# Gated cross-attention and ternary FFN: bank use, layer order and row-wise finish of the last block's FFN

### What does this kernel compute?

```python
x = x + tanh(g_xattn[0]) * attention(layernorm(x), ctx, Wq, Wk, Wv, Wo, bo)   # causal, 16 heads of 16
n = layernorm(x)
h = silu((n @ w1_w.T) * w1_s) * ((n @ w2_w.T) * w2_s)      # 256 -> 1024
h = gelu((h @ h1_w.T) * h1_s, approximate=False)           # 1024 -> 1024
h = gelu((h @ h2_w.T) * h2_s, approximate=False)           # 1024 -> 1024
return x + tanh(g_ffn[0]) * ((h @ w3_w.T) * w3_s)          # 1024 -> 256
```

### What does the change do?

For block 31, the last, the step list is a new one, `LAST`. In it FFN output tiles take all eight PSUM banks in turn, with waits of their own before a bank is written. L2 and L3 begin with input tiles 0 to 5 of output tiles 0, 1 and 2, and then take input tiles 6 and 7 of each of the three; the other output tiles run as before. L4 makes one row per bank: input tiles 0 to 5 of row 0, the same of row 1, then input tiles 6 and 7 of row 0, then of row 1. Scaling and residual addition are both made by VectorE, one row at a time, and each row is stored by a DMA of its own. The other blocks keep their list and banks.

```diff
--- before.py
+++ after.py
@@ -51,6 +51,14 @@
     kr.1+ X2.0 to.1 sy o.1 s.0+ n2.1 w3.3 a3.7 m.0+ x2.0 qr.0+ qr.1+ i.0+ X2.1 x2.1 rx+ e.0+ L4.2 y.0 z.0 z.1
     L4.3 s.1+ m.1+ lr+
 """)
+LAST = steps("""
+    L1.0 mv a1.0 L1.1 g.0 f.0 a1.1 L1.2 h.0 a1.2 g.1 f.1 l.0 L1.3 h.1 a1.3 g.2 f.2 l.1 sy L1.4 h.2 a1.4 g.3 f.3 l.2
+    L1.5 h.3 a1.5 g.4 f.4 l.3 L1.6 h.4 a1.6 g.5 f.5 l.4 L1.7 h.5 a1.7 g.6 f.6 l.5 h.6 g.7 f.7 l.6 h.7 l.7
+    L2.0 b2.0 L2.1 b2.1 a2.0 L2.2 b2.2 a2.1 w2.0 L2.3 b2.3 a2.2 w2.1 L2.4 b2.4 a2.3 w2.2 L2.5 b2.5 a2.4 w2.3
+    L2.6 b2.6 a2.5 w2.4 L2.7 b2.7 a2.6 w2.5 a2.7 w2.6 w2.7
+    L3.0 b3.0 L3.1 b3.1 a3.0 L3.2 b3.2 a3.1 w3.0 L3.3 b3.3 a3.2 L3.4 b3.4 a3.3 w3.1 L3.5 b3.5 a3.4 L3.6 b3.6 a3.5
+    w3.2 L3.7 b3.7 a3.6 a3.7 w3.3 L4.0 L4.1 L4.2 y.0 z.0 L4.3 y.1 z.1
+""")
 MISC_WORK = ("To", "O", "X2", "Q", "K", "V")
 HEAD_WORK = ("Q", "K", "V")
 SBANKS, MBANKS, PVBANKS = 2, 2, 1
@@ -88,6 +96,7 @@
     HALF = P // 2
     LOG_SCALE = math.log(32768.0)
     PAIR = 8
+    FIRST_TILES = 3
 
     with ExitStack() as ctx:
         def sb(name, shape, dt=F32):
@@ -177,6 +186,7 @@
         work = [bank(f"work{i}") for i in range(MBANKS)]
         pv = [bank(f"pv{i}") for i in range(PVBANKS)]
         ffn = [bank("ffn0"), bank("ffn1"), bank("ffn2")]
+        all_banks = s_bank + pv + work + ffn
 
 
         attn_w_in = sem("attn_w_in")
@@ -253,7 +263,12 @@
 
 
         def table(n):
-            return PROLOGUE if isinstance(n, int) and n == 0 else ORDER
+            if isinstance(n, int) and n in (0, BLOCKS):
+                return PROLOGUE if n == 0 else LAST
+            return ORDER
+
+        def is_last(j):
+            return isinstance(j, int) and j == BLOCKS - 1
 
         def step_bank(kind, k=0):
             return [step[:2] for step in MISC_STEPS].index((kind, k)) % MBANKS
@@ -282,11 +297,14 @@
         assert FFN_USES % 3 == 0
         L2_USE, L3_USE, L4_USE = KF, 2 * KF, 3 * KF + 1
 
-        def ffn_bank(u):
-            return u % 3
+        def ffn_bank(j, u):
+            return all_banks[u % KF] if is_last(j) else ffn[u % 3]
 
         def before_ffn(eng, j, u):
 
+            if is_last(j):
+                before_last_ffn(eng, j, u)
+                return
             u -= 3
             if u < 0:
                 if isinstance(j, int) and j == 0:
@@ -301,6 +319,24 @@
             else:
                 unused = 3 if u >= 3 * KF else 0
                 wait(eng, l3_sum, KF * j + (u - unused - L3_USE + 1))
+
+        def before_last_ffn(eng, j, u):
+
+            if u < SBANKS:
+                wait(eng, masked_ready, NQ * BLOCKS - SBANKS + u + 1)
+            elif u == SBANKS:
+                wait(eng, head_sum_ready, NQ // 2 * BLOCKS)
+            elif u < SBANKS + 1 + MBANKS:
+                wait(eng, x2lo_ready, ROWS * BLOCKS)
+            elif u < KF:
+                wait(eng, l3_sum, KF * j)
+                wait(eng, y_scaled, j)
+            elif u < L2_USE + KF:
+                wait(eng, l1_full, KF * j + (u - L2_USE + 1))
+            elif u < L3_USE + KF:
+                wait(eng, l2_sum, KF * j + (u - L3_USE + 1))
+            else:
+                wait(eng, l3_sum, KF * j + (u - L3_USE - KF + 1))
 
 
         @block.sync
@@ -426,8 +462,10 @@
                 body(n)
             body(BLOCKS - 1, next_head=False)
             body(BLOCKS, attn=False, next_head=False)
-            store(BLOCKS - 1)
-            sp.wait_ge(y_stored, 16 * BLOCKS)
+            for b in range(ROWS):
+                hold(y_ready, ROWS * (BLOCKS - 1) + b + 1)
+                sp.dma_start(out[(BLOCKS - 1) * ROWS + b], y[:, b]).then_inc(y_stored, 16)
+            sp.wait_ge(y_stored, 16 * (BLOCKS + ROWS - 1))
 
 
         @block.gpsimd
@@ -528,7 +566,7 @@
                         wait(pool, var2_ready, blk * ROWS + k + 1)
                         pool.tensor_tensor(rstd2[:, k:k + 1], var_eps2[:, k:k + 1], minus_half[:, 0:1], ALU.pow)\
                             .then_inc(rstd2_ready, 1)
-                    if kind == "z" and ffn_on:
+                    if kind == "z" and ffn_on and not is_last(j):
 
                         wait(pool, y_scaled, j + 1)
                         wait(pool, x1_moved, 16 * (j + 1))
@@ -643,19 +681,19 @@
 
                 f = full[:, m % 4]
                 wait(dve, tanh_ready, j * KF + m + 1)
-                dve.scalar_tensor_tensor(f, f, 1.0, ffn[ffn_bank(m)][:, 0:TOK], ALU.add, ALU.mult)\
+                dve.scalar_tensor_tensor(f, f, 1.0, ffn_bank(j, m)[:, 0:TOK], ALU.add, ALU.mult)\
                     .then_inc(silu_ready, 1)
 
             def l1_product(j, m):
 
                 f = full[:, m % 4]
                 wait(dve, silu_ready, j * KF + m + 1)
-                dve.scalar_tensor_tensor(f, ffn[ffn_bank(m)][:, TOK:2 * TOK], half_s12[:, m:m + 1], f,
+                dve.scalar_tensor_tensor(f, ffn_bank(j, m)[:, TOK:2 * TOK], half_s12[:, m:m + 1], f,
                                          ALU.mult, ALU.mult).then_inc(l1_full, 1)
 
             def sums(j, m, first_use, ready, done):
 
-                src = ffn[ffn_bank(first_use + m)]
+                src = ffn_bank(j, first_use + m)
                 wait(dve, ready, j * KF + m + 1)
                 dve.tensor_reduce(full[:, m % 4], src[:].rearrange("p (a t) -> p t a", a=2), AX_X, ALU.add).then_inc(done, 1)
 
@@ -720,13 +758,23 @@
                         sums(j, k, L3_USE, l3_ready, l3_sum)
                     if kind == "w3" and ffn_on:
                         lows(j, k, l3_hi, ha_hi, ha_lo, l3_lo)
-                    if kind == "y" and ffn_on:
+                    if kind == "y" and ffn_on and is_last(j):
+                        wait(dve, l4_ready, j + k + 1)
+                        wait(dve, y_stored, 16 * j)
+                        dve.tensor_tensor(y[:, k], ffn_bank(j, L3_USE + KF + k)[:, 0:E], s3_tg[:], ALU.mult)\
+                            .then_inc(y_scaled, 1)
+                    if kind == "y" and ffn_on and not is_last(j):
                         wait(dve, l4_ready, j + 1)
 
                         wait(dve, y_stored, 16 * j)
-                        dve.tensor_tensor(y[:], ffn[ffn_bank(L4_USE)][:].rearrange("p (b e) -> p b e", b=ROWS),
+                        dve.tensor_tensor(y[:], ffn_bank(j, L4_USE)[:].rearrange("p (b e) -> p b e", b=ROWS),
                                           s3_tg[:].unsqueeze(1).broadcast_to([P, ROWS, E]), ALU.mult)\
                             .then_inc(y_scaled, 1)
+                    if kind == "z" and ffn_on and is_last(j):
+
+                        wait(dve, y_scaled, j + k + 1)
+                        wait(dve, x1_moved, 16 * (j + 1))
+                        dve.tensor_tensor(y[:, k], y[:, k], x1_prev[:, k], ALU.add).then_inc(y_ready, 1)
                     if kind == "o" and here:
                         use = step_bank("O", k)
                         wait(dve, o_ready, blk * ROWS + k + 1)
@@ -854,14 +902,14 @@
                             wait(act, l4_ready, j)
                         act.activation(ha_hi[:, k], full[:, k % 4], ACT.Copy).then_inc(l1_hi, 1)
                     if kind == "a1" and ffn_on:
-                        use = ffn_bank(k)
+                        use = ffn_bank(j, k)
                         wait(act, l1_ready, j * KF + k + 1)
 
                         if k < 4:
                             wait(act, l3_lo, PAIRS * j)
                         else:
                             wait(act, l1_lo, j * KF + (k - 3))
-                        act.activation(full[:, k % 4], ffn[use][:, 0:TOK], ACT.Tanh, scale=half_s1[:, k:k + 1])\
+                        act.activation(full[:, k % 4], use[:, 0:TOK], ACT.Tanh, scale=half_s1[:, k:k + 1])\
                             .then_inc(tanh_ready, 1)
                     if kind == "W" and weights:
                         round_chunk(k)
@@ -1007,25 +1055,59 @@
                         here = next_head if ahead else attn
                         if kind == "L1" and ffn_on:
 
-                            use = ffn_bank(k)
+                            use = ffn_bank(j, k)
                             before_ffn(pe, j, k)
                             if k == 0:
                                 wait(pe, x2lo_ready, ROWS * j + ROWS)
-                            hidden(ffn[use][:, 0:TOK], W1_AT, KE, k, x2T_hi, x2T_lo, F)
-                            hidden(ffn[use][:, TOK:2 * TOK], W2_AT, KE, k, x2T_hi, x2T_lo, F).then_inc(l1_ready, 1)
+                            hidden(use[:, 0:TOK], W1_AT, KE, k, x2T_hi, x2T_lo, F)
+                            hidden(use[:, TOK:2 * TOK], W2_AT, KE, k, x2T_hi, x2T_lo, F).then_inc(l1_ready, 1)
                         if kind in ("L2", "L3") and ffn_on:
                             first_use, at, h, ready, split = {
                                 "L2": (L2_USE, H1_AT, ha, l2_ready, tile_split(l1_lo)),
                                 "L3": (L3_USE, H2_AT, hb, l3_ready, tile_split(l2_lo))}[kind]
-                            use = ffn_bank(first_use + k)
```

(49 more changed lines are left out.)

### Where does the old version spend its time?

The page is one execution under the profiler, slowest core; times in us unless marked ns, Lnnn a source line. Parts: engine busy times, 40 slices in busy tenths (PEclk is TensorE's granted clock), DMA queues, the critical chain, the costliest instruction groups (busy, mean ns, idle before and its releaser), DMA issues.

```text
span 1780.2 us, 39563 instructions
## 1 busy us (share of the span) xinstructions
PE 1717.8 (96%) x11078; PEld 1473.0 (83%) x11078; DVE 1316.9 (74%) x2771; ACT 1313.5 (74%) x3022; POOL 1093.8 (61%) x1647
## 2 busy tenths in 40 slices
PE   4599999999999999999999999999999999999998
PEld 3488888888888888888888888888888888888886
DVE  4877777777777777777777777777777777777764
ACT  3677777777777778777778777777777778777774
POOL 3567556567656567656667656656755656765652
PEclk7699999999999999999999999999999999999999
DMA  8544444544444544444544444554444444444420
GB/s 291 198 115 119 124 136 136 141 120 116 124 130 136 141 129 113 118 133 132 147 132 114 114 133 133 143 142 112 120 125 136 136 141 117 118 121 132 118 60 7
DMA packets 362523, 229.29 MB, mean 129 GB/s; under 512 B 274688, under 2 KB 332288, under 8 KB 360960
## 3 DMA queue, kind: packets, MB, share of 16 engines
q1 hardware_dynamic: 360336, 217.14, 43.9%
q10 hardware_dynamic: 2160, 11.81, 1.7%
HBM read 113.53 MB, written 41.94 MB: 87 GB/s over the span
## 4 chain that ended last, share of the span: by engine, by line
PE 87%; issue 3%; DVE 3%; ACT 1%; POOL 1%; DVEq 0%; POOLq 0%; ACTq 0%
PE ffn L983 68%; PE work L923 12%; PE pv L974 3%; PE s_bank L958 2%; PE work L1063 2%; DVE x L737 1%; DVE x2n L751 1%; DVE stats L740 1%; ACT probs L823 0%; DVE moments L743 0%; POOL hb L515 0%; DVEq L252 0%; DVE full L653 0%; POOL ha L510 0%; ACT L840 0%
## 5 line engine op out<-in xcount | busy, mean ns | idle before, releaser
L983 PE MATMUL ffn<-hb,W 128*128 128x512 f32 x2048 | 504.4, 399 | 1.4 <-POOL hb L515 1.3
L660 DVE TENSOR_REDUCE full<-ffn 128x256 f32<-128x512 f32 x512 | 349.4, 687 | 180.9 <-PE ffn L983 176.5
L983 PE MATMUL ffn<-ha,W 128*128 128x512 f32 x2048 | 479.8, 391 | 1.2 <-POOL ha L510 1.2
L983 PEld LDWEIGHTS ffn<-ha,W 128*128 128x128 f32 x2048 | 378.2, 188 | 80.6 <-POOL ha L510 2.4
L983 PEld LDWEIGHTS ffn<-hb,W 128*128 128x128 f32 x2048 | 375.2, 188 | 82.2 <-POOL hb L515 8.6
L823 ACT ACTIVATE probs<-probs,exp_bias 128x128 f32<-128x128 f32 x1024 | 320.9, 390 | 42.9 <-POOL exp_bias L478 41.8
L470 POOL TENSOR_TENSOR p_parts<-probs,p_parts 128x512 f16<-128x512 f32 x256 | 298.5, 1166 | 20.5
L983 PE MATMUL ffn<-x2T_hi,W 128*128 128x256 f32 x1024 | 257.7, 288 | 1.2 <-DVE full L653 0.6
L515 POOL TENSOR_TENSOR hb<-full,hb 128x256 fp32r<-128x256 f32 x256 | 187.4, 737 | 113.1 <-ACT full L841 105.3
L983 PE MATMUL ffn<-x2T_lo,W 128*128 128x256 f32 x1024 | 254.2, 284 | 0.0
L841 ACT ACTIVATE full<-full,cols 128x256 f32<-128x256 f32 x512 | 253.0, 494 | 0.0
(11 more groups left out here) (86 smaller groups left out, 2438.9 us busy)
## 6 DMA issues: line engine op xcount, KB each, us to landing
k<-k_saved SPq DMA_DIRECT2D x256, 128.0 KB, 2.7
q<-q_saved SPq DMA_DIRECT2D x256, 128.0 KB, 2.7
k_saved<-k_parts SPq DMA_DIRECT2D x32, 512.0 KB, 2.9
q_saved<-q_parts SPq DMA_DIRECT2D x32, 512.0 KB, 2.9
wnat<-in_ffn_w ACTq DMA_DIRECT2D x11, 1024.0 KB, 6.4
xT<-in_x_T SPq DMA_DIRECT2D x32, 256.0 KB, 3.2
cT<-in_ctx_T SPq DMA_DIRECT2D x32, 256.0 KB, 3.3
x_in<-in_x SPq DMA_DIRECT2D x32, 256.0 KB, 3.6
```

The source lines that it names most:

```text
L660: dve.tensor_reduce(full[:, m % 4], src[:].rearrange("p (a t) -> p t a", a=2), AX_X, ALU.add).then_inc(done, 1)
L983: return pe.matmul(dst, w, h, **flags)
```

### How long did it take before?

| | before |
|---|---|
| time, median of 3 runs | 1783.09 us (1780.82 to 1783.31) |
| the profiled execution: time, span | 1782.42 us, 1780.2 us |
| mean granted TensorE clock | 0.983 |
| PE busy | 1717.8 us, 96% of the span |
| DVE, ACT, POOL busy | 1316.9, 1313.5, 1093.8 us |
| the chain that ended last | PE 87%, issue 3%, DVE 3%, ACT 1%, POOL 1% |
| PE busy, from 1740 to 1750 and from 1770 to 1781 us | 9.53 us, 3.67 us |

### Did it help?

The kernel needs nearly the same time, 0.28% less.

| | before | after |
|---|---|---|
| time, median of 8 runs | 1781.72 us (1780.56 to 1783.31) | 1775.55 us (1772.70 to 1777.76) |
| profiled execution: time, span | 1782.42, 1780.2 us | 1775.41, 1773.3 us |
| start of L2 to start of L3 | 16.01 us | 14.59 us |
| start of L3 to start of L4 | 15.81 us | 14.50 us |
| start of L4 to the end | 10.52 us | 7.42 us |

The ratio of the times is 0.9972, with a 95% interval of 0.9963 to 0.9981: 5.0 us less, from 3.4 to 6.6; the two medians are 6.2 us apart. The three stretches give 1.42 + 1.31 + 3.10 = 5.83 us in the traces. The other 1.07 us of the difference between the two spans lie ahead of L2, where the arithmetic and its order are as before; the runs of one kernel spread over more than that.

A forecast was written before the change was run, and what follows sets the result against it. The prediction took TensorE to bound the last block's FFN. Its terms, 2.5 + 0.9 + 0.4 = 3.8 us less (0.21%), gave a forecast of 1779.2 us, with a range of 1776.8 to 1782.0.

The forecast's parts named there:

- the store's term: After the last result: the last store moves half the bytes, 0.4 us off the 4.2 us from issue to end.
- What bounds the last block: Last block's FFN: TensorE bounds it; three banks already suffice for L1, so eight banks by themselves buy nothing.
- The layer starts: Starts of L2 and L3: 18 matmuls before input tile 6 make both waits, 1.36 and 1.16 us, vanish: 2.5 us.
- Scaling and addition: After the last matmul: four VectorE operations of 0.42 us end about 1.3 us after it, not 2.2: 0.9 us less.
- The way it might have ended slower: Layer starts still wait and the second store queues behind the first for about 2.7 us: about 1785.5 us; slower 0.03.

### Why the prediction missed: the store's term was a fifth of what it measured

It forecast a fall of 3.8 us, to 1779.2 us with a range of 1776.8 to 1782.0. The direction was right, but the measured 1775.55 us lie below the range. The fall was 5.0 us (3.4 to 6.6) by the times, whose interval holds the 3.8, and 5.8 us in the last block's traces, which show the step that failed.

- **What bounds the last block.** That eight PSUM banks alone buy nothing was right for L2 and L3: with all eight banks but the old layer starts L2 took 16.02 us and L3 15.85, against 16.01 and 15.81 before. L1 ran without a gap on three banks already, from 1730.09 to 1737.86 us in the trace of before.
- **The layer starts.** Forecast were 2.5 us. At the start of L2 and of L3 TensorE waited for the low parts of the last two input tiles; 18 matmuls on six input tiles of three output tiles fill that time. Measured were 1.42 + 1.31 = 2.73 us in the traces, and with this part of the change alone the kernel took 2.5 us less (0.9 to 4.3).
- **Scaling and addition.** Forecast were 0.9 us, from four VectorE operations of 0.42 us in place of a scaling of 0.69 us and two GpSimd additions of 1.40 us together, the first begun before TensorE was done. Measured: 2.21 us from the last matmul to the result became 1.24 us, 0.97 us less.
- **The store: the step that failed.** The prediction took the 4.2 us from the issue of the last store to the end as what such a store costs, and gave 0.4 us for half the bytes and nothing for an earlier issue. The gain was 2.1 us: from the last result to the end it took 2.19 us instead of 4.32. The same store of 256 KB landed in 2.2 to 2.5 us in the other blocks; only the last took 3.8, and that comparison was to be had in the trace of before. The last store met an instruction fetch: one packet of 16 KB held one of the 16 DMA engines for 1.55 us, 17 packets of the store, one engine's share, began only when it was over, and the program ended behind them. With the new layer starts but the old finish (both rows scaled at once, added by GpSimd and stored by one DMA) the collision came back: the store took 3.8 us, and from the start of L4 to the end it was 10.51 us, against 10.52 before. With the whole change but one store for both rows, issued as soon as the shorter arithmetic allowed, the fetch was missed and the store took 2.2 us: in the traces 1.6 of the 2.1 us come from the earlier issue and 0.5 us from storing the rows apart. So the 0.4 us for half the bytes were near what they stood for; the 1.6 us were not in the sum. That the change gained them was luck: it moved the store ahead of a fetch that nobody had looked for.
- **The absolute time.** The forecast was taken off 1783.09 us, a median of three runs. Eight runs gave 1781.72 us, which puts 1.4 of the 3.7 us between forecast and result on the starting point. Of the other 2.3 us the store is 1.7, the layer starts are 0.2 and the arithmetic is 0.1. From the lower starting point the range would have reached down to 1775.4 us and just held the result, so the starting point and the store together put it outside.
- **The way it might have ended slower.** That the second store would queue behind the first for a full landing did not happen: issued 0.8 us apart, both landed in 1.7 us. The 1785.5 us given for that case come without a sum; 1783.09 us and a landing of 2.7 us make 1785.8. Nor did the new step list slow the first layer: TensorE waited at neither layer start.

The main cause of the measured outcome is thus in two nearly equal halves: no more waits at the starts of L2 and L3 (2.73 us), and a finish, from the start of L4 to the end, that is 3.10 us shorter, of which 0.97 us is arithmetic, 1.6 us a store issued early enough to miss an instruction fetch, and 0.5 us the split store. These are numbers of the traces.

The Trainium skill, Runtime: NRT & Kernel Launch, section Instruction fetch mechanics, says that each sequencer fetches its next 16 KiB of instructions through a DMA queue of its own while it runs, and that the cost is mostly hidden. The traces agree on the packets of 16 KB of one queue, while those of a second instruction queue were of 8 KB; the cost was not hidden here, since the last store landed 1.4 us later than the median of the others. The Trainium skill, DMA: Bandwidth & Descriptors, section Queues, rings and completion order, says that a DMA engine that serves several queues finishes a whole packet before it turns to another. The trace of before agrees: the 17 packets that came last began at 1778.27 us, when the 16 KB packet, over at 1778.29, let go.

What stays open: which engine's instructions the fetch brings, and why it comes 6.9 to 7.2 us after the start of L4 in the traces of all six kernels, with the old finish and with the new. A hint points to TensorE or ScalarE, whose work ended at the same time after the start of L4 in all six (the last matmul began at 3.7 us, and TensorE's drain instruction stood at 6.0 to 6.4; ScalarE was done at 1.9), while the ends of VectorE, GpSimd and SyncE moved with the finish. No run tested it. Whether the new layer starts need the eight banks, or would do with three, was not measured. Whether every run without a profile met it was not seen either; the times only agree with it.

### What carries over to other kernels?

The drain of the last block is worth its own step list: with nothing left to interleave, begin several output tiles of a layer with the inputs that are ready, and hand the result on in pieces. Compare the last instance of a transfer with the others of its shape before its time is taken for a cost: 3.8 us against a median of 2.4 says that something else is in it. Ask of every transfer behind which nothing runs what else the DMA engines carry then, since one engine that is held makes the whole transfer late.

### What did the runs show of the hardware?

In the last 40 us of the six traces an instruction fetch of 16 KB took one DMA engine for 0.92 to 1.45 us where it held up no store, and for 1.55 and 1.64 us in the two traces where it held a store up. Both times the store landed in 3.8 us instead of 2.2 to 2.5. Moving the same 256 KB store 1.36 us later cost only 0.32 us at the end, and having its result 0.97 us earlier, as one store, gained 2.6 us.
